# Row sums split around the last tile's copy, feature products moved behind them, and a shorter degree chain

### What is the reference?

```python
def _gcn(x, A, W, b):
    n = A.shape[0]
    Ah = A + 2.0 * jnp.eye(n, dtype=A.dtype)
    deg = Ah.sum(axis=1)
    d_safe = jnp.where(deg > 0, deg, 1.0)
    dn = jnp.where(deg > 0, jax.lax.rsqrt(d_safe), 0.0)
    An = dn[:, None] * Ah * dn[None, :]
    return An @ (x @ W) + b
...
for i in range(1, DEPTH + 1):
    A2 = _augment(A)                                    # (A + I)(A + I), diagonal set to 0
    x, A, perm = _topk_pool(x, A2, pool_w[i - 1])       # keeps half of the nodes
    x = _bn(jax.nn.relu(_gcn(x, A, conv_w[i], conv_b[i])), bn_g[i], bn_b[i])
```

### What does the change do?

The row sums are done in two passes over the level's column tiles: the pass over `asum` does not wait for the last tile, the pass over the last tile does. On convolutions 1 to 3 both passes stand ahead of the feature products, and two (level 1) or four (levels 2 and 3) idle matmuls stand behind them. The degree chain takes the sum, its maximum with 1e-30 and its comparison with 0 each straight from the row sums, so that the root waits for one VectorE operation instead of three. Ten idle matmuls are put ahead of the last layer's adjacency product. The PSUM banks are planned in the new order.

```diff
         def plan_gcn(g):
             q = QL[GL[g]]
+            if g in (1, 2, 3):
+                bk.plan(f"rowsum{g}", 1)
             for c in range(q):
...
-            if g in (1, 2, 3):
-                bk.plan(f"rowsum{g}", 1)
             bk.plan(f"conv{g}", q, accs)
...
-            "deg": [(l, 2) for l in levels],
+            "deg": [(l, 1) for l in levels],
...
             def degree_root(l):
-                act.wait_ge(*at("deg", l, 2))
+                act.wait_ge(*at("deg", l, 1))
                 nc.scalar.activation(degs[:, 1, 0:TL[l]], degs[:, 0, 0:TL[l]], ACT.Sqrt)\
                     .then_inc(sem("deg_root"), 1)
...
                 if l == 0:
                     dve.wait_ge(sem("rows_act"), 8)
                     dve.wait_ge(sem("rows_dve"), 8)
-                    own.did(V.tensor_scalar(degs[:, 0, :], rows[:, :], 2.0, None, ALU.add))
+                    V.tensor_scalar(degs[:, 0, :], rows[:, :], 2.0, 1e-30, ALU.add, ALU.max).then_inc(sem("deg"), 1)
+                    V.tensor_scalar(degs[:, 2, :], rows[:, :], 2.0, 0.0, ALU.add, ALU.is_gt)\
+                        .then_inc(sem("deg_mask"), 1)
+                    dve.wait_ge(sem("deg_mask"), 1)
                 else:
 
                     bk.wait_full(dve, f"rowsum{l}")
-                    bk.read(V.tensor_scalar(degs[:, 0, 0:n], aux(f"rowsum{l}")[:, 0:n], 1.0, None, ALU.add),
+                    V.tensor_scalar(degs[:, 0, 0:n], aux(f"rowsum{l}")[:, 0:n], 1.0, 1e-30, ALU.add, ALU.max)\
+                        .then_inc(sem("deg"), 1)
+                    bk.read(V.tensor_scalar(degs[:, 2, 0:n], aux(f"rowsum{l}")[:, 0:n], 1.0, 0.0, ALU.add, ALU.is_gt),
                             f"rowsum{l}")
                     bk.wait_read(dve, f"rowsum{l}")
-                own.settle()
-                V.tensor_scalar(degs[:, 2, 0:n], degs[:, 0, 0:n], 0.0, None, ALU.is_gt).then_inc(sem("deg"), 1)
-                dve.wait_ge(*at("deg", l, 1))
-                V.tensor_scalar(degs[:, 0, 0:n], degs[:, 0, 0:n], 1e-30, None, ALU.max).then_inc(sem("deg"), 1)
                 dve.wait_ge(*at("deg_root", l, 1))
...
             def row_sums(l):
 
-                for c in range(TL[l]):
+                def add(part, first):
+                    for t in range(TL[l]):
+                        ins = T.matmul(aux(f"rowsum{l}")[:, t:t + 1], part[:, t * P:(t + 1) * P], ones[:, 0:1],
+                                       start=first and t == 0, stop=not first, skip_group_check=True)
+                    return ins
+
+                for c in range(TL[l] - 1):
                     pe.wait_ge(*at("unit", l, c + 1))
                     sel_read(pe, l, c)
                 if l < 3:
                     pe.wait_ge(*at("asum", l, TL[l] - 2))
-                first = asum[l] if l < 3 else aT[l][:, 0, :]
                 bk.wait_free(pe, f"rowsum{l}")
-                for t in range(TL[l]):
-                    sl = slice(t * P, (t + 1) * P)
-                    o = aux(f"rowsum{l}")[:, t:t + 1]
-                    T.matmul(o, first[:, sl], ones[:, 0:1], start=True, stop=False)
-                    ins = T.matmul(o, aT[l][:, TL[l] - 1, sl], ones[:, 0:1], start=False, stop=True)
-                bk.filled(ins, f"rowsum{l}")
+                add(asum[l] if l < 3 else aT[l][:, 0, :], True)
+                pe.wait_ge(*at("unit", l, TL[l]))
+                sel_read(pe, l, TL[l] - 1)
+                bk.filled(add(aT[l][:, TL[l] - 1, :], False), f"rowsum{l}")
...
             def conv(g, ready, passes=None):
...
+                if g in (1, 2, 3):
+                    row_sums(l)
                 for q in range(QL[l]):
                     y(q)
                 if g in (1, 2, 3):
-                    row_sums(l)
+                    idle_product(f"conv{g}", 0, 2 * min(g, 2))
...
             to_natural("unet_nat", lambda q: pe.wait_ge(*at("bn", 6, q + 1)), zT0, 0)
+            idle_product("prod3", 0, 10)
             product("prod3", x_ready(3), None, [(lambda: None, both)], hooks={
```

### What did one profiled run look like?

The page is one execution under the profiler, slowest core; times in us unless marked ns, Lnnn a source line. Parts: engine busy times, 40 slices in busy tenths (PEclk is TensorE's granted clock), DMA queues, the critical chain, the costliest instruction groups (busy, mean ns, idle before and its releaser), DMA issues.

```text
span 802.7 us, 10401 instructions
## 1 busy us (share of the span) xinstructions
PE 725.9 (90%) x3808; PEld 397.8 (50%) x3808; DVE 279.4 (35%) x722; ACT 227.0 (28%) x426; POOL 147.4 (18%) x133
## 2 busy tenths in 40 slices
PE   3899999989979699999999989789876798998898
PEld 2556554465535555554445456444444343444355
DVE  5777675044375533110011011511233435115601
ACT  4566632122056432111011023520323211112311
POOL 5699800000024250210010000240030000000000
PEclk9999979999989999999999989999898999999799
DMA  8355279997003940410220003269328001100001
GB/s 295 134 189 205 103 313 405 369 324 265 1 1 119 403 135 1 158 60 33 64 78 26 27 27 158 79 226 396 125 72 314 1 1 29 77 1 7 1 1 53
DMA packets 33400, 105.84 MB, mean 132 GB/s; under 512 B 6104, under 2 KB 15216, under 8 KB 30032
## 3 DMA queue, kind: packets, MB, share of 16 engines
q1 hardware_dynamic: 27984, 82.35, 28.1%
q0 software_dynamic: 5376, 22.94, 8.3%
HBM read 75.12 MB, written 46.93 MB: 152 GB/s over the span
## 4 chain that ended last, share of the span: by engine, by line
PE 79%; DVE 9%; ACT 6%; DMA 3%; issue 2%; POOL 1%; DVEq 0%; ACTq 0%; POOLq 0%
PE ps L1401 21%; PE ps L1654 21%; PE ps L1358 6%; PE ps L1556 5%; PE ps L1314 4%; PE ps L1726 4%; PE ps L1354 3%; PE ps L1746 2%; PE ps L1509 2%; PE ps L1321 2%; PE ps L1387 2%; PE ps L1639 1%; ACT mid L817 1%; DMA big<-adj_unit,perm 1%; ACT mid L698 1%
## 5 line engine op out<-in xcount | busy, mean ns | idle before, releaser
L1401 PE MATMUL ps<-big,mid 128*128 128x512 f16 (+1 forms) x768 | 178.0, 391 | 7.4 <-DVE mid L967 2.6
L1654 PE MATMUL ps<-big 128*128 (+1 forms) x768 | 167.4, 379 | 2.4 <-DVE big L1224 2.0
L1401 PEld LDWEIGHTS ps<-big,mid 128*128 128x128 f16 (+1 forms) x768 | 76.3, 100 | 101.6 <-issue 22.0
L1654 PEld LDWEIGHTS ps<-big 128*128 (+1 forms) x768 | 74.7, 98 | 91.2 <-issue 2.9
L682 ACT ACTIVATE mid<-ps 128x512 f32<-128x512 f32 (+2 forms) x53 | 30.0, 590 | 245.3 <-PE ps L1654 137.7
L1321 PE MATMUL ps<-ident,ones 128*128 128x512 f16 x224 | 57.5, 400 | 0.4 <-DVE big L1126 0.4
L1556 PE MATMUL ps<-mid,big 128*128 128x512 f32 (+1 forms) x84 | 44.7, 638 | 10.1 <-ACT big L784 8.8
L1358 PE MATMUL ps<-mid 128*128 128x512 f32 x96 | 51.6, 620 | 0.0
L987 DVE SCALAR_TENSOR_TENSOR big<-ps,big 128x512 f16<-128x512 f32 x64 | 41.8, 686 | 25.3 <-ACT big L718 25.3
L577 POOL TENSOR_TENSOR mid<-mid 128x2048 f32<-128x2048 f32 x11 | 49.8, 4525 | 0.0
L1224 DVE COPY big<-ps 128x1024 f16<-128x1024 f16 x16 | 10.4, 687 | 103.6 <-PE ps L1639 103.3
(11 more groups left out here) (209 smaller groups left out, 806.5 us busy)
## 6 DMA issues: line engine op xcount, KB each, us to landing
adjT_part<-big SPq DMA_DIRECT2D x8, 2048.0 KB, 22.1
big<-adjT_part SPq DMA_DIRECT2D x8, 2048.0 KB, 13.2
mid<-in_adj SPq DMA_DIRECT2D x12, 1024.0 KB, 4.8
res<-in_adj SPq DMA_DIRECT2D x4, 1024.0 KB, 4.8
a1T_rows<-mid SPq DMA_DIRECT2D x8, 512.0 KB, 2.6
a_rows<-big SPq DMA_DIRECT2D x8, 512.0 KB, 2.6
x_nat<-in_x SPq DMA_DIRECT2D x4, 256.0 KB, 4.0
features<-mid SPq DMA_DIRECT2D x1, 1024.0 KB, 26.6
```

The lines of the kernel that those rows point to most:

```text
L1401: ins = T.matmul(ps[:, q, :], xx[:, k, :], atp[j][:, k, q * 512:(q + 1) * 512], start=start and n == 0, stop=stop and n == len(pairs) - 1, ...
L1654: ins = T.matmul(ps[:, bk.bank(f"sel0_{c}_{half}"), :], sel_b[c % 3][jb][:, k, :], sel_l[jl][:, k, half * 512:(half + 1) * 512], start=sta ...
```

### How fast was the old version?

| | before |
|---|---|
| time, median of 3 runs (lowest to highest) | 803.39 us (802.67 to 805.15) |
| profiled execution: its time, its span | 804.47 us, 802.7 us |
| TensorE matmuls busy in the span | 725.9 us (90%) |
| VectorE, ScalarE, GpSimd busy | 279.4 us, 227.0 us, 147.4 us |
| chain that ended last, by engine | PE 79%, DVE 9%, ACT 6%, DMA 3%, issue 2% |
| mean granted TensorE clock | 0.957 of full speed |

### What was expected?

The prediction took one serial chain, from TensorE's last adjacency tile through sums, degree chain and scaling to the convolution, as setting the time where the change acts. 4.5 + 0.7 + 0.9 = 6.1 us off 803.4 gave 797.3 us, range 793.8 to 800.8.

### Faster or slower?

Run time went down by 1.4%.

| | before | after |
|---|---|---|
| time, median of 4 runs (lowest to highest) | 803.03 us (802.48 to 805.15) | 792.37 us (788.26 to 793.88) |
| ratio after to before, 95% interval | | 0.9857 (0.9828 to 0.9885) |
| profiled execution: its time, its span | 804.47 us, 802.7 us | 793.88 us, 792.1 us |
| mean granted TensorE clock | 0.957 | 0.965 |

The kernel became 10.7 us faster by the medians.

The account below looks back on a forecast made before the run.

Parts of the forecast that it names:

- shorter serial stretch: Last adjacency tile to convolution: starts earlier by 1.7 us on level 1, about 1.9 on level 2, 0.9 on level 3; 4.5 us.
- small gain there: Level 3's serial chain: about 0.9 us saved, since the last tile's mask comes late.
- 0.45 us off the root chain: Level 1, behind the row sums: root chain about 0.45 us shorter, so `dn` comes near 471.3.
- let the feature products end 0.9 us behind `dn`: Level 1: feature products end near 472.2, `dn` near 471.3; scaling then takes 1.13 us, convolution starts near 473.6.
- The clock: TensorE's half-clock starts: 0.9 us gained at the three convolutions and 0.7 us at the last layer's product.
- full-clock start of the three convolutions: Convolutions 1 to 3: denser work may spare part of their half-clock start, 0.9 us.
- the ten idle matmuls ahead of the last product: Last layer: 4.3 us at half clock, delaying the product 1.7 us; clock rises some 3 us sooner, 0.7 us left.
- The feared way to a slower kernel: Sums first lower the clock: feature products 3.5 us, convolutions 3 us, idle matmuls 1.7 us more; about 807 us; slower 0.03.

### Why the direction was right and the size was not

The gain has two causes of similar weight, a shorter serial stretch and a clock that no longer starts the next product at half speed. The forecast saw the first almost fully and the second at a fifth of its size.

**The shorter serial stretch: forecast 4.5 us, measured 5.0.** The forecast took 1.7, 1.9 and 0.9 us off the stretch between the last adjacency matmul and the convolution's product on levels 1, 2 and 3. The traces show 8.83 to 6.74, 6.58 to 4.56 and 4.44 to 3.53 us, so 2.09 + 2.02 + 0.91 = 5.02 us. The same short stretches appeared with every idle matmul taken out (6.74, 4.56, 3.52). On level 3 the second pass of the sums waited 0.66 us for the last tile's mask, the reason that the forecast gave for the small gain there. The order is the larger part: with the feature products put back ahead of the sums, and everything else as changed, the stretches were 8.01, 6.25 and 3.95 us, 3.4 us longer.

**The degree chain came off the critical path on levels 1 and 2.** The forecast took 0.45 us off the root chain on the way to `dn`, and on level 1 it let the feature products end 0.9 us behind `dn`, so that they set the start of the scaling. The trace agrees: on levels 1 and 2 of the kernel after, the scaling of `y` waits for the feature products (0.68 and 0.63 us of idle time, ended by TensorE), not for `dn`. So in the new order the two operations saved lie mostly beside the path there, and the forecast did not count them on level 1. On level 3 `dn` comes last (ScalarE's scaling waits 0.50 us, ended by VectorE's `dn`). This is read from the timeline; a kernel with the old chain and the new order was not run.

**The clock: forecast 1.6 us, measured 8.0 us at the four products.** This is the step that failed: the mechanism was named, and its term was put at a fifth. The forecast gave 0.9 us to a full-clock start of the three convolutions, and 0.7 us net to the ten idle matmuls ahead of the last product, on the assumption that they run at half clock throughout (4.3 us) and delay the product 1.7 us. In the profile before, all four products began at a granted clock of 0.50 (1.2 GHz); after, all four began at 1.00 (2.4 GHz). The three convolution products fell from 24.35, 8.80 and 3.84 us to 22.74, 6.74 and 2.20 (5.3 us where 0.9 was forecast). The profile before held that size: their first windows at 0.50 last 3.24, 3.89 and 3.14 us, and half of that, 5.1 us, is what the full clock would give back (an estimate from these rows); the forecast gave no reason for counting on less than a fifth of it. The ten idle matmuls took 3.1 us, since the clock rose while they ran; the first 96 matmuls of the last product fell from 23.74 to 20.72 us (3.0 us), and the product started only 0.4 us later behind its transposes (738.34 - 732.00 against 745.85 - 739.89). In all 5.31 + 3.02 - 0.38 = 7.95 us. The last term varies between executions: over the eight profiled kernels the 96 matmuls took 20.7 to 20.9 us behind ten idle matmuls and 23.74, 22.18 and 23.79 us without them. The ten alone, put into the kernel before, made it 2.5 us faster (801.72 against 804.20 us, ratio 0.9968, 0.9949 to 0.9987, that is 1.0 to 4.1 us), where the term of the forecast was 0.7.

**What holds the clock differs by level.** With the new order and no idle matmul, level 1 kept the full clock (22.74 us) and levels 2 and 3 lost it (8.32 and 3.87 us). With idle matmuls and the old order, level 3 kept it (2.20 us) and levels 1 and 2 lost it (24.96 and 8.82 us). Level 2 needed both (6.74 us in each of the two traces that had both). The clock was seen to fall at the end of the one-column sums or in the wait behind them, and, with the new order and no idle matmul in the convolutions, on levels 2 and 3 between 0.2 us ahead of the product's start and 0.7 us behind it. Where the product began at full clock, the feature products, idle matmuls or both had run between the sums and it. The Trainium skill, page "TensorE: Matmul & The Clock Gate", section "Part 1: The HAM clock gate", says that the throttled state is the default and activity releases it. The granted clocks here agree in part: the clock stood at 0.50 when the ten idle matmuls began and at 1.00 for the product behind them, but without the ten the clock of one execution also fell at the end of the one-column sums while TensorE was busy without a gap (1.50 of 1.50 us around the fall, at 0.63 on average).

**Where some of it went.** In the profile after, the clock was lower in places that the change does not touch: convolution 4's product took 8.06 us instead of 6.68, and the largest product of the way up 15.34 instead of 13.99. The windows of the kernel after over convolution 4's start and over that product's start (granted clock third from the right):

```profile
611.35:615.00 3.65, 3.65 (x5) 1.40 (x6) 0.74 (x4) 0.60 (x1) 0.00 (x0) 0.50 0.58 233
655.74:659.00 3.26, 3.26 (x9) 1.23 (x10) 0.67 (x1) 0.00 (x0) 0.00 (x0) 0.58 0.00 0
```

That is 1.38 + 1.35 = 2.7 us. It is not shown to come from the change: over the eight profiled kernels convolution 4's product took 5.15 us in four and 6.4 to 8.1 us in the others, and the other product 14.0 us in five and 15.3 us in three, with and without the change. Up to level 1's last adjacency matmul this execution was 0.9 us ahead (465.65 against 466.53 us); of the change only level 0's degree chain lies there, and the eight traces spread over 3.0 us at that point, so its share is open. From level 1's product to level 2's last adjacency matmul the kernel after gained 0.4 us (63.72 to 63.34), and from level 2's product to level 3's last adjacency matmul it lost 1.0 us (25.11 to 26.09, at a mean granted clock of 0.87 against 0.93). The sum 5.0 + 5.3 + 3.0 - 0.4 - 2.7 + 0.9 + 0.4 - 1.0 = 10.5 us stands against 10.6 us between the two rounded spans. Since 2.7 us lost and 0.9 us ahead are accidents of these two executions as far as is known, it is partly luck that they differ by as much as the medians (10.7).

**Main cause.** The order and the chain without any idle matmul took 796.49 us (ratio 0.9913, 0.9883 to 0.9943), and the idle matmuls alone in the kernel before 797.95 us (0.9930, 0.9898 to 0.9961): 6.7 and 5.3 us, and both together 10.7. So by the medians a little over half comes from the new order (5.0 us of serial path, and 1.6 us in level 1's product by its clock), and a little under half from TensorE running its next product at 2.4 instead of 1.2 GHz behind matmuls that compute nothing. That both halves are real is clear of the noise; which is the larger is not.

**The feared way to a slower kernel was real, but small.** The forecast named a clock that falls under the sums and slows the feature products. It happened in one of four profiled executions with the new order: the feature products took 3.48 us instead of 2.03 and the stretch 8.37 instead of 6.74 us. The product behind still ran at full clock (22.74 us), so it cost that execution 1.6 us there and did not turn the result.

**The range was too narrow.** Four executions of the changed kernel lay between 788.26 and 793.88 us, with mean granted clocks from 0.974 down to 0.965 in the same order. Only the slowest of them lies in the forecast range, 793.8 to 800.8 us. The ends of a range of 7 us left no room for a clock term five times as large.

### What carries over to other kernels?

Cost a wait of TensorE twice: by its own length, and by what the matmuls behind it lose if the granted clock has fallen; the window at the next product's start shows it (0.50 against 1.00), and here that second price was the larger one in the profiled executions (8.0 against 5.0 us). The profile before holds its size: half of the time that the next product spends at 0.50. Order the work so that what needs no result of a serial chain runs under it, and keep the work that needs no such result for the place next to the product. Where a gap remains, a few idle matmuls can pay for themselves even if they delay the product a little, but their worth has to be measured in place: the same ones did nothing on levels 1 and 2 in the old order.

### What was not expected of the hardware?

- Ten idle matmuls, begun at half clock after a stretch of transposes, took 3.1 us and not 4.3 in the kernel after: the granted clock averaged 0.71 over them and was 1.00 for the product behind. In four of the five profiled kernels that have them they took 3.1 to 3.2 us, in the fifth 2.3 us, where the clock was at 1.00 from the start.
- Executions of one program differ by more than the terms under study: 788.63 to 798.06 us in four runs without the ten idle matmuls, 792.67 to 801.26 in nine runs of the kernel before with all idle matmuls, 799.03 to 807.34 in all runs of the kernel before. The profiled executions differ in where the clock falls and rises. The Trainium skill, page "TensorE: Matmul & The Clock Gate", section "Part 1: The HAM clock gate", says that the number of matmuls at the lower clock changes from run to run of one kernel. The spread here agrees: the mean granted clock of four executions of the changed kernel went from 0.965 to 0.974. So a difference of 1 us was read from the traces, and the times of the smaller edits could not settle it.
- On level 1 the reciprocal behind the root started 0.64 us after VectorE's last operation, on level 2 0.30 us, at the same code. It was off the path there, and its cause was not looked into.
